# A four-layer graph network: the gated mixing split between GpSimd and VectorE, with norms, loads, row-sum inverses and taps in another order

## What was changed

The mixing is written as (product x norm) x gate + (1 - gate) x `side`. The second term is made by GpSimd during the projections, which takes two multiply-adds and one product for each pair where there was one multiply-add. VectorE's first operation multiplies by the gate where it subtracted `side`, and VectorE adds the second term in one operation over the pair; GpSimd's two operations behind the product go away. Beside that, the first norms of the second graph are found at the end of step 0's program on GpSimd, the first load of the first matrix is one tile and then seven, the second matrix is loaded with two transfers of four tiles each, the row-sum inverse takes one operation in another form, the three scalings by the taps become one operation, and the inverses of the first graph are found in step 1 where they were found in step 2. In the instruction streams that are not shown, waits on the mixing go from GpSimd's signal to VectorE's, and waits on a tile of the second matrix go to the transfer that holds it.

```diff
@@ -54,8 +54,8 @@
 
 
 
-FIRST_LOADS = ([0, 1, 2], [3, 4, 5, 6, 7])
-SECOND_LOADS = ([], [0, 1, 2, 3], [4, 5, 6, 7])
+FIRST_LOADS = ([0], [1, 2, 3, 4, 5, 6, 7])
+SECOND_LOADS = ((0, 0), (0, 4), (4, 8))
 X_BEHIND, ROWS_BEHIND = 4, 6
 
 
...
@@ -361,11 +365,11 @@
                 if n == 1:
                     load_half_x(0, 1)
                 if n == T - 1:
-                    adj_there(X_BEHIND)
+                    first_there(X_BEHIND)
                     load_half_x(1, 0)
                     load_half_x(1, 1)
                     sp.dma_start(second_weight, weights[:, FIRST]).then_inc(load_second, 16)
-                    adj_there(ROWS_BEHIND)
+                    first_there(ROWS_BEHIND)
             sp.dma_start(constants[:, D:], small[:, D:]).then_inc(load_small, 16)
 
             for tile in PASSED[-STAGES:]:
...
@@ -641,7 +645,7 @@
 
 
             def exponential(step, u):
-                act.wait_ge(pool_mix.sem, pool_mix.at(step, u + 1))
+                act.wait_ge(dve_mix.sem, dve_mix.at(step, u + 1))
                 nc.scalar.activation(expo[:, u % 2], mixed[:, u % 2], ACT.Relu, scale=-1.0).then_inc(act_relu.sem, 1)
                 act.wait_ge(act_relu.sem, act_relu.at(step, u + 1))
                 nc.scalar.activation(expo[:, u % 2], expo[:, u % 2], ACT.Exp, scale=-1.0).then_inc(act_exp.sem, 1)
...
@@ -794,14 +798,14 @@
 
                 dve.wait_ge(act_sums.sem, act_sums.at(step.layer_before(), 1))
                 dve.wait_ge(load_small, 16)
-                nc.vector.tensor_scalar(norms[:, s, INV_SUM, :], sums[:, s, 1, :], ROW_SUM_EPS, None,
-                                        ALU.add).then_inc(dve_shifted.sem, 1)
+                nc.vector.scalar_tensor_tensor(norms[:, s, INV_SUM, :], sums[:, s, 1, :], ROW_SUM_EPS, sums[:, s, 1, :],
+                                               ALU.add, ALU.max).then_inc(dve_shifted.sem, 1)
                 dve.wait_ge(dve_shifted.sem, dve_shifted.at(step, 1))
                 nc.vector.reciprocal(norms[:, s, INV_SUM, :], norms[:, s, INV_SUM, :]).then_inc(dve_inv.sem, 1)
                 dve.wait_ge(dve_inv.sem, dve_inv.at(step, 1))
-                for k in range(1, TAPS):
-                    nc.vector.tensor_scalar(norms[:, s, CONV + k, :], norms[:, s, INV_SUM, :],
-                                            taps[:, k:k + 1], None, ALU.mult)
+                nc.vector.tensor_tensor(norms[:, s, CONV + 1:CONV + TAPS, :],
+                                        norms[:, s, INV_SUM:INV_SUM + 1, :].to_broadcast([P, TAPS - 1, T]),
+                                        taps[:, 1:TAPS].unsqueeze(2).to_broadcast([P, TAPS - 1, T]), ALU.mult)
 
 
             def turned(step, u):
...
@@ -863,8 +867,14 @@
                     nc.vector.tensor_tensor(y_buffer(step, u)[:, t % 2, :], source, side[:, t, :],
                                             ALU.add).then_inc(dve_last.sem, 1)
                     return
+                if t % 2 == 0:
+                    dve.wait_ge(pool_gate.sem, pool_gate.at(step, u + 1))
                 nc.vector.scalar_tensor_tensor(mixed[:, u % 2, t % 2, :], source, norm_of(step, t),
-                                               side[:, t, :], ALU.mult, ALU.subtract).then_inc(dve_last.sem, 1)
+                                               gate[:, t, :], ALU.mult, ALU.mult).then_inc(dve_last.sem, 1)
+                if t % 2 == 1:
+                    dve.wait_ge(dve_last.sem, dve_last.at(step, t + 1))
+                    nc.vector.tensor_tensor(mixed[:, u % 2], mixed[:, u % 2], pair(side, u),
+                                            ALU.add).then_inc(dve_mix.sem, 1)
 
 
             def statistics_free(step, u):
...
@@ -937,7 +947,7 @@
                     else:
                         dve.wait_ge(pe_x.sem, pe_x.at(step, t + 1))
                     remainder(step, 0, t, x_bank(step, t)[:, 0:D], norm_of(step, t) if step.gated else 1.0)
-                    if step.layer == CHAIN and t == SUMS_AFTER:
+                    if step.place == 3 and t == SUMS_AFTER:
                         take_sums(step)
                     if step.place == 0 and t == TURNED_FIRST - 1:
                         for u in range(TURNED_FIRST, PAIRS):
@@ -946,6 +956,8 @@
                         residual(before, 2 + residual_places(step).index(t))
                 if step.layer == 0:
                     find_flag(step)
+                if step.place == 1:
+                    take_sums(STEPS[2])
                 for stage in range(step.last_stage + 1):
                     if step.place == LATE_SPLIT and stage == 1:
                         split_weights(range(EARLY, MATRICES))
@@ -982,12 +994,13 @@
                 pool.dma_start(adj[s][:, m, :], adj_t[s, m]).then_inc(adj_loaded[s][m], 16)
 
             def load_second(n):
-                if not SECOND_LOADS[n]:
+                first, end = SECOND_LOADS[n]
+                if first == end:
                     return
                 pool.wait_ge(load_x[1][1], 16)
                 pool.sem_inc(waits_apart, 1)
-                for m in SECOND_LOADS[n]:
-                    load_adj(1, m)
+                pool.dma_start(adj[1][:, first:end, :],
+                               adj_t[1, first:end].rearrange("m p n -> p m n")).then_inc(adj_loaded[1][end - 1], 16)
 
             def find_norms(step, u):
                 pool.wait_ge(act_degree.sem, act_degree.at(step, 2 * u + 2))
@@ -1013,17 +1026,13 @@
             def gates(step, u):
                 pool.wait_ge(act_gate.sem, act_gate.at(step, 2 * u + 2))
                 pool.sem_inc(waits_apart, 1)
-                nc.gpsimd.tensor_scalar(pair(gate, u), pair(gate, u), 0.5, 0.5, ALU.mult,
+                nc.gpsimd.tensor_scalar(pair(gate, u), pair(gate, u), -0.5, 0.5, ALU.mult,
+                                        ALU.add).then_inc(pool_rest.sem, 1)
+                pool.wait_ge(pool_rest.sem, pool_rest.at(step, u + 1))
+                nc.gpsimd.tensor_tensor(pair(side, u), pair(side, u), pair(gate, u), ALU.mult).then_inc(pool_kept.sem, 1)
+                pool.wait_ge(pool_kept.sem, pool_kept.at(step, u + 1))
+                nc.gpsimd.tensor_scalar(pair(gate, u), pair(gate, u), -1.0, 1.0, ALU.mult,
                                         ALU.add).then_inc(pool_gate.sem, 1)
-
-
-            def mix(step, u):
-                pool.wait_ge(dve_last.sem, dve_last.at(step, 2 * u + 2))
-                pool.wait_ge(pool_gate.sem, pool_gate.at(step, u + 1))
-                nc.gpsimd.tensor_tensor(mixed[:, u % 2], mixed[:, u % 2], pair(gate, u),
-                                        ALU.mult).then_inc(pool_mul.sem, 1)
-                pool.wait_ge(pool_mul.sem, pool_mul.at(step, u + 1))
-                nc.gpsimd.tensor_tensor(mixed[:, u % 2], mixed[:, u % 2], pair(side, u), ALU.add).then_inc(pool_mix.sem, 1)
 
 
             def inverse_deviation(step, u):
...
@@ -1080,13 +1089,11 @@
                 if step.place == SLOTS:
 
                     pool.wait_ge(load_small, 16)
-                if step.layer == 0:
+                if step.place == 0:
                     find_norms(step, 0)
                 if step.place == 0:
                     for m in FIRST_LOADS[0]:
                         load_adj(0, m)
-                if before is not None and before.gated:
-                    mix(before, PAIRS - 1)
                 if before is not None and step.gated and step.layer:
                     inverse_deviation(before, 2)
                 for u in range(PAIRS):
@@ -1099,7 +1106,7 @@
                     if step.place == 0 and u == 0:
                         for m in FIRST_LOADS[1]:
                             load_adj(0, m)
-                    if step.place == 1 and u == 0:
+                    if step.place == 1 and u == 2:
 
                         pool.wait_ge(w_hi_made, EARLY)
                         nc.gpsimd.tensor_tensor(w_lo[:, :, PLACE[FIRST], :], weight_f32(FIRST),
@@ -1113,20 +1120,15 @@
                         inverse_deviation(before, 3)
                 if step.place == 1:
                     inverse_deviation(before, 2)
-                if step.gated:
-                    mix(step, 0)
                 if step.place == 0:
                     load_second(0)
                 if step.place == 1:
                     inverse_deviation(before, 3)
-                if step.gated:
-                    mix(step, 1)
                 if step.place == 0:
                     load_second(1)
                 inverse_deviation(step, 0)
-                if step.gated:
-                    mix(step, 2)
                 if step.place == 0:
+                    find_norms(STEPS[1], 0)
                     load_second(2)
                 inverse_deviation(step, 1)
                 if step.layer == LAST:
...
```

More of the change, by code:

```diff
@@ L259, in gnn_stack @@
         dve_link = signal("dve_link", {CHAIN: 2 * T})
+        dve_mix = signal("dve_mix", gated(PAIRS))
         dve_last = signal("dve_last", every(T))
@@ L269, in gnn_stack @@
```

(22 more changed lines are left out.)

## What the kernel has to compute

```python
# layers 0 and 2 (layer 0 takes abs(adj) for the degrees)
norm = ((jnp.sum(adj, axis=-1) + 1e-06) ** (-0.5))[..., None]
f_hom = jnp.einsum('bnd,de->bne', x, theta) * norm
f_hom = jnp.einsum('bnm,bmd->bnd', adj, f_hom) * norm
f_het = jnp.einsum('bnd,de->bne', x, W_h)
gate = jax.nn.sigmoid(jnp.einsum('bnd,de->bne', x, W_t) + b_t)
out = jax.nn.elu(gate * f_hom + (1.0 - gate) * f_het)
# layer 1
adj_norm = adj / (adj.sum(axis=2, keepdims=True) + 1e-9)
curr = jnp.einsum('bni,oi->bno', h, W)
out = conv_w[0] * curr
for k in range(1, 4):
    curr = jnp.einsum('bnm,bmo->bno', adj_norm, curr)
    out = out + conv_w[k] * curr
out = out + conv_b[0]
out = jnp.where(out >= 0, out, 0.2 * out)
# layer 3
out = jnp.einsum('bnm,bmo->bno', adj, jnp.einsum('bni,io->bno', x, weight)) + bias
# after each layer
x = _layernorm(x + out, axis=-1)
```

## Baseline

| | |
|---|---|
| time, median of 3 | 334.6 us (332.57 to 336.25) |
| the profiled execution's own time, its span | 333.35 us, 331.6 us (slowest core; cores 327.9 to 331.6) |
| TensorE busy | 300.8 us (91%) |
| VectorE busy | 220.9 us (67%) |
| GpSimd busy | 157.4 us (47%) |
| ScalarE busy | 153.0 us (46%) |
| chain that ended last, by engine | TensorE 53%, VectorE 16%, GpSimd 11%, DMA 7%, ScalarE 6% |
| mean granted TensorE clock of the cores | 0.978 to 0.992 |

### Profiler output for the unedited kernel

The page is one execution under the profiler, slowest core; times in us unless marked ns, Lnnn a source line. Parts: engine busy times, 40 slices in busy tenths (PEclk is TensorE's granted clock), DMA queues, the critical chain, the costliest instruction groups (busy, mean ns, idle before and its releaser), DMA issues.

```text
span 331.6 us, 6059 instructions; the slowest of 8 cores (327.9 to 331.6 us)
## 1 busy us (share of the span) xinstructions
PE 300.8 (91%) x2244; PEld 284.9 (86%) x2244; DVE 220.9 (67%) x469; ACT 153.0 (46%) x335; POOL 157.4 (47%) x252
## 2 busy tenths in 40 slices
PE   2788997979968899999999999999999998899992
PEld 1666896768968899999999999989988998899991
DVE  0677379765999757448764537693699559967452
ACT  2686468494554343213443212474367526443522
POOL 0343299964968610004960001343674365974732
PEclk9999999799998999999999999999999999999997
DMA  7999999932000000000000000000000000000131
GB/s 199 284 341 333 254 328 320 339 87 104 3 0 0 3 0 2 2 0 2 1 3 0 2 0 2 0 2 1 2 0 3 0 2 0 1 2 1 54 139 68
DMA packets 6944, 23.89 MB, mean 72 GB/s; under 512 B 768, under 2 KB 1152, under 8 KB 6656
## 3 DMA queue, kind: packets, MB, share of 16 engines
q1 hardware_dynamic: 4608, 15.08, 14.5%
q0 software_dynamic: 2304, 8.39, 8.2%
HBM read 21.37 MB, written 2.10 MB: 71 GB/s over the span
## 4 chain that ended last, share of the span: by engine, by line
PE 53%; DVE 16%; POOL 11%; DMA 7%; ACT 6%; issue 5%; SPq 1%; POOLq 0%; DVEq 0%; ACTq 0%
PE product_ps L522 39%; DMA stage_adj<-in_adj_rows 7%; PE x_ps L455 5%; DVE y L895 4%; POOL mixed L1026 3%; PE product_ps L455 3%; DVE y L891 2%; POOL mixed L1023 2%; PE turn_ps L412 2%; PE product_ps L469 2%; POOL rstd L1037 2%; DVE f_lo L825 2%; PE logit_ps L469 2%; ACT f_hi L679 1%; DVE mixed L866 1%
## 5 line engine op out<-in xcount | busy, mean ns | idle before, releaser
L522 PE MATMUL product_ps<-f_hi,adj 128*128 128x256 f32 x768 | 189.6, 288 | 3.4 <-DVE f_lo L825 1.7
L522 PE MATMUL product_ps<-f_lo,adj 128*128 128x256 f32 x768 | 186.1, 283 | 0.0
L522 PEld LDWEIGHTS product_ps<-f_hi,adj 128*128 128x128 f32 x768 | 146.9, 191 | 5.4 <-DVE f_lo L825 2.3
L522 PEld LDWEIGHTS product_ps<-f_lo,adj 128*128 128x128 f32 x768 | 147.2, 192 | 0.0
L1033 POOL TENSOR_SCALAR rstd<-mean_var 128x2 f32<-128x2 f32 x32 | 8.2, 255 | 112.3 <-DVE mean_var L914 111.7
L654 ACT ACTIVATE x<-y,shift,rstd 128x256 f32<-128x256 f32 x63 | 34.2, 595 | 30.5 <-POOL shift L1039 30.5
L582 ACT ACTIVATE xt_hi<-turn_ps 128x512 fp32r<-128x512 f32 x32 | 18.9, 596 | 61.6 <-PE turn_ps L412 61.6
L825 DVE SCALAR_TENSOR_TENSOR f_lo<-product_ps,norms,f_hi 128x256 fp32r<-128x256 f32 x40 | 19.2, 479 | 27.1 <-ACT f_hi L738 25.1
L455 PE MATMUL x_ps<-w_hi,xt_hi 128*128 128x512 f32 (+1 forms) x80 | 29.2, 365 | 4.5 <-DVE w_lo L920 3.4
L738 ACT ACTIVATE f_hi<-product_ps,norms 128x256 fp32r<-128x256 f32 x32 | 14.5, 472 | 36.2 <-PE product_ps L522 36.2
L810 DVE TENSOR_TENSOR xt_lo<-turn_ps,xt_hi 128x512 fp32r<-128x512 f32 x32 | 21.8, 685 | 12.2 <-ACT xt_hi L582 11.9
(11 more groups left out here) (92 smaller groups left out, 522.6 us busy)
## 6 DMA issues: line engine op xcount, KB each, us to landing
stage_adj<-in_adj_rows SPq DMA_DIRECT2D x16, 512.0 KB, 9.2
adj<-in_adj_t POOLq DMA_DIRECT2D x16, 512.0 KB, 11.3
x<-in_x SPq DMA_DIRECT2D x4, 512.0 KB, 5.5
stage_adj<-in_weights SPq DMA_DIRECT2D x1, 1024.0 KB, 5.3
out<-x SPq DMA_DIRECT2D x1, 1024.0 KB, 4.1
out<-x SPq DMA_DIRECT2D x3, 256.0 KB, 2.2
gate<-in_weights SPq DMA_DIRECT2D x1, 512.0 KB, 7.2
constants<-in_small SPq DMA_DIRECT2D x1, 258.5 KB, 10.3
```

What stands on the lines that cost most here:

```text
L522: last = nc.tensor.matmul(product_bank(step, stage, t), block, f, start=(m == 0 and part is f_hi), stop=(m == T - 1 and part is f_lo))
```

## On the chip

The kernel now needs 0.7% less time.

The changed kernel takes 331.1 us (median of 19 runs) where the kernel before, run beside it, took 333.4 us: a ratio of 0.993, 95% interval 0.9916 to 0.9944. It is 0.7% faster, 2.3 us where 9 us were forecast. Its profiled execution took 330.68 us. Two of the 19 runs of the kernel before (355.7 and 355.8 us) and one of the ten of the last experiment (345.1 us, at a lower granted clock on one die) were slow executions, and the ratios leave them out.

A forecast was written before the change was run, and what follows sets the result against it. TensorE was held not always the bound in layer 0, stalling or slowed between 50 and 117 us while the other engines hand over tile pairs. Terms −3, −4, −1 and −1 sum to −9 us: 326 us, 8 in 10 between 320 and 333.

The forecast's parts named there:

- the second graph's norms, found earlier: Second graph's first norms, for which ScalarE waited 3.6 us, are found earlier: −3 us.
- made during the projections, where GpSimd has idle time: The weights are made on GpSimd during the projections, in its idle time; no cost was put in the sum.
- the 340 us: Counter-case: GpSimd's weight stage, about 2 us more per pair between norms; four uncovered delays, 8 us, would give 340 us.
- Row-sum inverses, taps and the last mix of layer 0: Inverses and taps (taps alone 2.5 us) moved ahead of the crowded stretch and merged, with the shorter last mix: −4 us.
- A faster VectorE: VectorE's operation takes 0.98 us with GpSimd idle, 1.67 us beside its mixing; this pays for the added sum, about 0.7 us.
- a pair's shorter mixing: Two GpSimd passes leave the chain behind each product, one VectorE sum joins; a pair's delay shrinks by about 2 us.
- Layer 2: The changed mixing in layer 2 saves 1 us on the path.
- Row loads first: Loading the rows first saves 1 us on the path; against it, earlier second-matrix loads compete with its rows.

The follow-up runs named there:

- the last experiment: The changed kernel with the first graph's row-sum inverses and taps put back into step 2, merged form kept: 333.12 us, ratio 0.997.

## Afterwards

### Why the prediction was wrong

**The main cause.** The kernel was expected at 326 us, 9 us below the 334.6 us of three earlier runs, and took 331.1 us, 2.3 us below the kernel before that ran beside it, because the new weight stage on GpSimd stands between the norms that ScalarE waits for. GpSimd works through its program in order. In step 0 (layer 0 of the first graph) it made the weights of one pair in 4.2 us and of the next in 3.7 us, where the old stage took 0.62 us, and the following norms, small operations whose degrees were ready, came only after them: ScalarE stood 3.14 and 2.76 us for norms, and the last low part of step 0 (the point at which its projections end) was begun at 38.7 us instead of 33.1 us, median of the cores, and at 39.2 instead of 35.9 us on the slowest. With nothing changed but the order, all norms of a layer-0 step ahead of its first weights, that point came at 32.8 us, ScalarE's waits for norms over the whole program fell from 9.3 to 1.0 us (4.3 us in the kernel before) and the kernel took 325.6 us. The Trainium skill's page "PSUM — Partial Sum Buffer", section "Engine vs sequencer instructions", calls the queues of ScalarE, VectorE and GpSimd strict FIFO; the trace agrees: norms whose degrees ScalarE had finished by 32.7 us began at 35.63 us, behind the weights.

**The step that failed.** The prediction booked −3 us for the second graph's norms, found earlier, and took the weights as free, "made during the projections, where GpSimd has idle time". The idle time was there as a sum, but it lay in waits for degrees and gates, and work put into it moved everything behind it on that engine. It named this very mechanism as what speaks against it, 2 us for each of four pairs, and left it out of the sum; the 340 us that it gave for that case don't follow from its own terms either, since 8 us on 326 us are 334 us. As measured the step from the kernel before to the end of step 0 was +5.6 us, and the wait of 3.6 us that went in step 1 gave 1.5 us, as waits of 0.65 and 1.77 us for later norms came there. With the norms first, step 1 won nearly what the term had booked: from 41.5 to 38.9 us between the ends of steps 0 and 1, −2.6 us. That this kernel comes out at 325.6 us, near the 326 us forecast, is in part luck, since other terms of the sum missed both ways, as told below.

**Row-sum inverses, taps and the last mix of layer 0: −4 us was right**, −4.0 us between the first and the last low part of step 2's projections. The parts were other than thought. The 2.5 us of the three taps were hardly their own work: the shortest of these operations took 0.22 us and the longest 1.32 us, beside GpSimd. Put back into step 2 in its merged form the work took 1.5 us and the stretch grew by 1.5 us. With the mixing left on GpSimd and the row-sum work moved and merged, the stretch shrank by 2.4 us; by difference the split mixing gave the other 1.6 us.

**A faster VectorE: right; a pair's shorter mixing: right in size, but little of it reached ScalarE.** VectorE's residual beside GpSimd's mixing, before (group by line, mean in ns behind the busy time):

```profile
L895 DVE SCALAR_TENSOR_TENSOR y<-expo,y 128x512 f32<-128x512 f32 x16 | 22.3, 1393 | 0.6
```

and without it, in the changed kernel, with the added sum:

```profile
L905 DVE SCALAR_TENSOR_TENSOR y<-expo,y 128x512 f32<-128x512 f32 x16 | 14.1, 880 | 0.6
...
L876 DVE TENSOR_TENSOR mixed<-mixed,side 128x512 f32<-128x512 f32 x16 | 11.7, 731 | 0.6
```

The second operation of the residual fell from 22.3 to 14.1 us in all, 1393 to 880 ns each, and the first one from 17.2 to 12.4 us; these 13.0 us pay for the 11.7 us of the new sum. With the mixing put back on GpSimd, and all else as changed, the second operation took 1365 ns again. The Trainium skill's page "SBUF — State Buffer", section "Who interferes with whom", says that a VectorE instruction with two SBUF inputs contends with a GpSimd instruction that reads SBUF; the trace agrees, with 0.69 us for the operation while GpSimd stood idle and 1.67 us beside its mixing. The 0.98 us that the prediction took for an idle GpSimd was not that: GpSimd worked on a gate until 78.61 us, for nearly half of that operation, which began at 78.16 us.

The pair's mixing was forecast to get about 2 us shorter. From the end of VectorE's second operation on a pair's products to the finished mixing it took 3.2 us before and takes 0.7 us now (medians over all cores and pairs). But ScalarE, which had mostly taken the pair at once (median 0.03 us later), now comes to it 2.6 us later (median), as it works through its own program in order; its exponential begins 3.6 us behind the products on average, where it was 4.1 us.

**Layer 2: −1 us was too small.** From the end of the first graph's projections in layer 2 to that of its projections in layer 3 the change wins 3.1 us, of which 1.1 us are lost again in the stretches before and behind.

**Row loads first, −1 us: not shown.** With the old loads the kernel took 330.6 us and step 0 ended at 38.0 us, 0.5 and 0.7 us below the changed kernel, the first within the noise; while the norms were late, the order of the loads had nothing to give. Whether it helps once the norms are first was not tried.

**What the split mixing was worth.** With the mixing left on GpSimd and the rest of the change kept the kernel took 329.5 us, with the whole change 331.1 us, and with the whole change and the norms first 325.6 us. Set against the kernel with the mixing left, the split is a gain of about 4 us that its place in GpSimd's program used up and, by the medians, turned into a loss of 1.6 us; for that last part the intervals of the two ratios (0.985 to 0.992 and 0.992 to 0.994) overlap slightly. What the norms first would give with the mixing left on GpSimd was not tried.

### What to carry to other kernels

Idle time of an in-order engine is no free room: look at what stands behind the place where work is put, and who waits for it. Small operations that other engines wait for (here norms of 0.9 us) go ahead of bulk work that is needed later (here weights of 2.5 to 4.2 us a pair), and a mechanism that would undo the gain is priced into the sum, from the timeline of the engine that takes the work. Work moved from GpSimd to VectorE can be paid for by VectorE getting faster (here 13.0 us won against 11.7 us added), so price both engines when it moves.

### What the hardware showed beyond that

The late norms cost more than their wait on most cores. TensorE stood for 1.3 us of 30–35 us and 1.8 us of 35–41 us on the slowest core, and the clock granted there was 0.75 and 0.78, part of these stretches at 1.2 instead of 2.4 GHz, so the first products ran slower. In the chain of waits, the same 26 matmuls in the changed kernel

```profile
40.55 4.31 PE product_ps L526 x26
```

and before:

```profile
36.84 3.33 PE product_ps L522 x26
```

Over 35–41 us six of the eight cores of that execution had 0.72 to 0.79 and two had 1.00; in the kernel before all eight had 1.00. These two had stood too, for 2.4 and 1.6 us, so the length of the stop there does not tell them apart. They had the shortest spans, 325.5 and 324.9 us against 325.9 to 328.9 us; what the clock alone costs was not measured apart from the wait. In the run with the norms first the slowest core kept 1.00 in that window.

A VectorE operation on 128x8 elements also gets longer beside GpSimd: the shifted row sum took 1.05 us at 80 us in the changed kernel, with GpSimd at work on its weights, and 0.16 us in step 2 where the work was put back and GpSimd stood idle.
